# Expert loop of a two-layer mixture of experts: rotating PSUM banks for turned rows, turned activations and outputs

**Profile.** The page is one execution under the profiler, slowest core; times in us unless marked ns, Lnnn a source line. Parts: engine busy times, 40 slices in busy tenths (PEclk is TensorE's granted clock), DMA queues, the critical chain, the costliest instruction groups (busy, mean ns, idle before and its releaser), DMA issues. The chain is left out here.

```text
span 1369.2 us, 27015 instructions
## 1 busy us (share of the span) xinstructions
PE 1230.8 (90%) x8148; PEld 904.2 (66%) x8148; DVE 935.5 (68%) x2002; ACT 784.9 (57%) x2230; POOL 848.8 (62%) x911
## 2 busy tenths in 40 slices
PE   7699999838999999999999999999998779999990
PEld 5488888725666665666666666666665648888880
DVE  5675333247888888888888888888887577533335
ACT  5455665516656665666665566566556555555552
POOL 5267776516766767667667667667666246766652
PEclk8899999958999999999999999999999889999995
DMA  9311111122121222221122121122121431111116
GB/s 306 107 41 46 49 48 46 38 62 47 47 49 46 47 62 47 47 63 37 43 62 47 47 62 45 45 52 48 47 47 32 147 110 40 46 47 48 47 39 189
DMA packets 86473, 86.44 MB, mean 63 GB/s; under 512 B 10496, under 2 KB 77056, under 8 KB 85824
## 3 DMA queue, kind: packets, MB, share of 16 engines
q1 hardware_dynamic: 73024, 63.99, 17.5%
q0 software_dynamic: 9088, 18.63, 4.8%
q10 hardware_dynamic: 4224, 2.10, 0.5%
HBM read 35.53 MB, written 15.60 MB: 37 GB/s over the span
## 5 line engine op out<-in xcount | busy, mean ns | idle before, releaser
L1371 POOL TENSOR_SCALAR at_prob<-at_prob,at_rec 128x128 f32<-128x128 f32 (+3 forms) x256 | 315.4, 1237 | 233.7 <-DVE at_rec L1541 232.5
L1624 ACT ACTIVATE at_prob<-at_s,at_nb 128x128 f32<-128x128 f32 (+3 forms) x512 | 265.4, 526 | 63.7 <-DVE at_nb L1533 59.6
L1633 ACT ACTIVATE at_probT<-at_pt 128x128 f32<-128x128 f32 (+3 forms) x256 | 104.9, 436 | 235.4 <-PE at_pt L1464 235.4
L1533 DVE TENSOR_REDUCE at_nb<-at_s 128x2 f32<-128x256 f32 (+3 forms) x256 | 208.6, 816 | 10.5 <-PE at_s L1450 10.5
L1000 DVE TENSOR_TENSOR f_hid<-f_b,f_silu 128x512 f32<-128x512 f32 x142 | 98.1, 691 | 170.0 <-PE f_b L886 146.9
L844 POOL DMA_INDIRECT f_xb<-xn_dram,f_source x142 | 147.8, 1041 | 86.7 <-issue 40.5
L853 POOL DMA_INDIRECT ys_dram<-f_y,f_target x142 | 140.0, 986 | 93.6 <-issue 58.6
L1464 PE MATMUL at_pt<-ident,at_prob 128*128 128x128 f32 x1280 | 184.6, 276 | 14.2 <-POOL at_prob L1371 9.7
L1445 PE MATMUL at_s<-at_KT,at_QT 64*128 64x128 f32 (+3 forms) x1024 | 175.7, 462 | 5.2 <-DMA at_KT<-at_R 3.8
L1365 POOL TENSOR_TENSOR at_R<-at_turned 128x512 f32<-128x512 f32 x128 | 159.6, 1266 | 30.7 <-DVE at_turned L1527 30.7
L1527 DVE TENSOR_TENSOR at_turned<-at_pj,rope 128x1024 f32<-128x1024 f32 x122 | 148.8, 1220 | 39.7 <-PE at_pj L1411 39.6
(11 more groups left out here) (261 smaller groups left out, 2144.7 us busy)
## 6 DMA issues: line engine op xcount, KB each, us to landing
at_QT<-at_R SPq DMA_DIRECT2D x128, 128.0 KB, 2.3
at_KT<-at_R SPq DMA_DIRECT2D x128, 128.0 KB, 2.4
f_gate<-gate_t SPq DMA_DIRECT2D x16, 256.0 KB, 4.7
f_up<-up_t SPq DMA_DIRECT2D x16, 256.0 KB, 6.3
xn_dram<-f_xn SPq DMA_DIRECT2D x16, 256.0 KB, 4.3
f_down<-down_t SPq DMA_DIRECT2D x2, 2048.0 KB, 8.1
at_got<-ys_dram SPq DMA_DIRECT2D x16, 256.0 KB, 3.4
f_got<-ys_dram SPq DMA_DIRECT2D x16, 256.0 KB, 5.1
```

The costliest lines, as they stand in the source:

```text
L1371: pool.tensor_scalar(w, w, rec[:, q, 1:2], None, ALU.mult).then_inc(probB_ready, 1)
L1533: dve.tensor_reduce(nb[:, q, :], s_bank[q % 2][:, :, 0:(q + 1) * P], axis=AX, op=ALU.max, negate=True).then_inc(nb_ready, 1)
L1624: act.activation(prob[q][:, h, :], s_bank[q % 2][:, h, 0:n], ACT.Exp, bias=nb[:, q, h:h + 1], scale=1.0, accum_out=sums[:, q, h:h + 1]).th ...
```

**Timings so far.**

- median of 3 runs: 1371.36 us (1368.59 to 1371.57)
- the profiled execution's own time: 1371.61 us
- span of the profiled execution: 1369.2 us
- PE busy: 1230.8 us (90%)
- DVE busy: 935.5 us (68%)
- ACT busy: 784.9 us (57%)
- POOL (GpSimd) busy: 848.8 us (62%)
- mean granted TensorE clock: 0.959 of full speed

**Computes.**

```python
def _L0_ffn_ref(hidden_states, router_w, gate_w, up_w, down_w):
    x = hidden_states.reshape(-1, h)
    router_logits = x @ router_w.T
    top_vals, top_idx = jax.lax.top_k(router_logits, TOPK)
    routing_weights = jax.nn.softmax(top_vals, axis=-1)
    combine = jnp.sum(jax.nn.one_hot(top_idx, E, dtype=x.dtype) * routing_weights[..., None], axis=1)
    out = jnp.zeros_like(x)
    for e in range(E):
        g = x @ gate_w[e].T
        u = x @ up_w[e].T
        y = jax.nn.silu(g) * u @ down_w[e].T
        out = out + combine[:, e:e + 1] * y
    return out.reshape(b, s, h)
...
    x = x + 0.5 * _L0_ffn_ref(_layernorm(x, axis=-1), ...)
    x = x + _L0_attn_ref(_layernorm(x, axis=-1), L0_attn_W_qkv, L0_attn_W_out)
    x = x + 0.5 * _L0_ffn_ref(_layernorm(x, axis=-1), ...)
```

**Change tried.** The three kinds of small results no longer have banks of their own. Banks 4 to 7 are handed out in a ring, in the order in which TensorE fills them, and each fill first waits until the reader of what the bank held four fills earlier is done (`free`). The token counts (step 3) and the four parts of the finding (steps 12 to 15) take turns in the same ring, with a bank of their own each. Therefore they are taken out of PSUM otherwise: the counts after the product of step 3 and not ahead of the low part; the found places in four parts, one at the end of each of the steps 12 to 15 (a copy and three additions), where one reduction over all four stood ahead of the low part in step 15. A new semaphore, `taken`, counts these five instructions.

```diff
--- before.py
+++ after.py
...
@@ -456,17 +458,27 @@
         for m in range(c * count, (c + 1) * count):
             one = pe.matmul(bank, self.at_spot[:, m, :], self.named[:, m, 0:2 * cols],
                             start=(m == first), stop=(m == last))
-        if c == 3:
+        if r == 1 or c == 3:
             one.then_inc(self.psum, 1)
 
-    def take_found(self, dve, r, bank):
-        cols, link = self.cols[r], self.link
-        dve.wait_ge(self.psum, self.FOUND[r])
-        if r == 0:
-            link(dve.tensor_copy(self.found[:, :, cols.start:cols.stop], bank.rearrange("p (a c) -> p a c", a=2)))
+    def take_found(self, dve, bank):
+        cols, link = self.cols[0], self.link
+        dve.wait_ge(self.psum, self.FOUND[0])
+        link(dve.tensor_copy(self.found[:, :, cols.start:cols.stop], bank.rearrange("p (a c) -> p a c", a=2)))
+
+    def take_counts(self, dve, bank):
+        dve.wait_ge(self.psum, self.COUNTED[1])
+        dve.tensor_copy(self.counts[:, :, :].rearrange("p a c -> p (a c)"), bank).then_inc(self.taken, 1)
+        dve.wait_ge(self.taken, 1)
+
+    def take_later(self, dve, c, bank):
+        later = self.later_found[:, :, :].rearrange("p a c -> p (a c)")
+        dve.wait_ge(self.psum, self.FOUND[1] + c)
+        if c == 0:
+            dve.tensor_copy(later, bank).then_inc(self.taken, 1)
         else:
-            link(dve.tensor_reduce(self.later_found[:, :, :].rearrange("p a c -> p (a c)"),
-                                   bank.rearrange("p (q x) -> p x q", q=4), axis=AX, op=ALU.add))
+            dve.tensor_tensor(later, bank, later, ALU.add).then_inc(self.taken, 1)
+        dve.wait_ge(self.taken, 2 + c)
 
     def join_found(self, dve):
 
...
@@ -782,7 +794,7 @@
         hid = [sb(f"hid{k}", [P, F], ctx=work) for k in range(2)]
         hidT = [sb(f"hidT{k}", [P, FC, P], ctx=work) for k in range(2)]
         y = [sb(f"y{r}", [P, P], ctx=work) for r in range(AHEAD)]
-        gate_bank, up_bank, hid_bank, x_bank, y_bank = bank[0:2], bank[2:4], bank[4:6], bank[6], bank[7]
+        gate_bank, up_bank = bank[0:2], bank[2:4]
 
         xb_in = [sem(f"xb_in{k}") for k in range(AHEAD)]
         xt_psum = sem("xt_psum2")
...
@@ -809,14 +821,11 @@
             all_hi = sem("all_hi")
             all_lo = sem("all_lo")
 
-
         COUNT_AT = 3
         FIND_AT = 12
         TAKE_AT = FIND_AT + 3
         LATER = E * (NB - LEAD)
-        later_counts = x_bank[:, P:P + 2 * LATER]
         QUARTER = 2 * len(routing.cols[1])
-        later_found = x_bank[:, P:P + 4 * QUARTER]
 
         def has(j, d):
 
...
@@ -825,6 +834,35 @@
         def uses(j, r):
 
             return (j - r) // AHEAD
+
+
+
+
+        hid_bank, x_bank, y_bank, count_bank, found_bank = {}, {}, {}, {}, {}
+        filled = [None] * 4
+        turn = 0
+
+        def next_bank(of, j, reader, value):
+            nonlocal turn
+            of[j] = bank[4 + turn % 4], filled[turn % 4]
+            filled[turn % 4] = reader, value
+            turn += 1
+
+        for j in range(-1, BLOCKS + 3):
+            if has(j, -2):
+                next_bank(hid_bank, j - 2, hidT_ready, j - 1)
+            if j == COUNT_AT:
+                next_bank(count_bank, 0, routing.taken, 1)
+            if FIND_AT <= j <= TAKE_AT:
+                next_bank(found_bank, j - FIND_AT, routing.taken, 2 + j - FIND_AT)
+            if has(j, 1):
+                next_bank(x_bank, j + 1, xlo_ready, j + 2)
+            if has(j, -3):
+                next_bank(y_bank, j - 3, y_ready, j - 2)
+
+        def free(pe, of, j):
+            if of[j][1] is not None:
+                pe.wait_ge(*of[j][1])
 
         with nc.Block() as block:
 
...
@@ -871,8 +909,8 @@
                 def turn_rows(j, r):
                     pe.wait_ge(xb_in[r], 16 * uses(j, r) + 16)
 
-                    wait(pe, xlo_ready, j)
-                    pe.transpose(x_bank[:, 0:P], xb[r][:, :], ident[:, :]).then_inc(xt_psum, 1)
+                    free(pe, x_bank, j)
+                    pe.transpose(x_bank[j][0][:, 0:P], xb[r][:, :], ident[:, :]).then_inc(xt_psum, 1)
 
                 def project(j, k, e):
                     pe.wait_ge(xlo_ready, j + 1)
...
@@ -888,19 +926,19 @@
 
                 def turn_hidden(j, k):
                     pe.wait_ge(hid_ready, j + 1)
-                    wait(pe, hidT_ready, j - 1)
+                    free(pe, hid_bank, j)
                     for c in range(FC):
-                        one = pe.transpose(hid_bank[k][:, c * P:(c + 1) * P], hid[k][:, c * P:(c + 1) * P],
+                        one = pe.transpose(hid_bank[j][0][:, c * P:(c + 1) * P], hid[k][:, c * P:(c + 1) * P],
                                            ident[:, :])
                     one.then_inc(hidT_psum, 1)
 
                 def project_down(j, k, e):
                     pe.wait_ge(hidT_ready, j + 1)
-                    wait(pe, y_ready, j)
+                    free(pe, y_bank, j)
                     if j == 0:
                         pe.wait_ge(down_in, 16)
                     for c in range(FC):
-                        one = pe.matmul(y_bank[:, 0:P], hidT[k][:, c, :],
+                        one = pe.matmul(y_bank[j][0][:, 0:P], hidT[k][:, c, :],
                                         down[:, bass.ds(e, 1), c, :].rearrange("p a d -> p (a d)"),
                                         start=(c == 0), stop=(c == FC - 1))
                     one.then_inc(y_psum, 1)
...
@@ -919,12 +957,11 @@
                         if has(j, -2):
                             turn_hidden(j - 2, k)
                         if j == COUNT_AT:
-                            pe.wait_ge(xlo_ready, j + 1)
-                            routing.count_tokens(pe, 1, later_counts[:, 0:LATER], later_counts[:, LATER:2 * LATER])
+                            free(pe, count_bank, 0)
+                            routing.count_tokens(pe, 1, count_bank[0][0][:, 0:LATER], count_bank[0][0][:, LATER:2 * LATER])
                         if FIND_AT <= j <= TAKE_AT:
-                            pe.wait_ge(xlo_ready, j + 1)
-                            c = j - FIND_AT
-                            routing.find(pe, 1, c, later_found[:, c * QUARTER:(c + 1) * QUARTER])
+                            free(pe, found_bank, j - FIND_AT)
+                            routing.find(pe, 1, j - FIND_AT, found_bank[j - FIND_AT][0][:, 0:QUARTER])
                         if has(j, 1):
                             turn_rows(j + 1, (j + 1) % AHEAD)
                         if has(j, -3):
...
@@ -940,19 +977,19 @@
                         act.wait_ge(hidT_psum, j - 1)
 
                         wait(act, y_psum, j - 3)
-                        act.activation(hidT[k][:, :, :], hid_bank[k][:, :].rearrange("p (c q) -> p c q", q=P),
+                        act.activation(hidT[k][:, :, :], hid_bank[j - 2][0][:, :].rearrange("p (c q) -> p c q", q=P),
                                        ACT.Copy).then_inc(hidT_ready, 1)
                     if has(j, 1):
                         act.wait_ge(xt_psum, j + 2)
 
                         wait(act, gu_psum, 2 * (j - 1) + 2)
-                        act.activation(xt[1 - k][:, 0, :], x_bank[:, 0:P], ACT.Copy).then_inc(xhi_ready, 1)
+                        act.activation(xt[1 - k][:, 0, :], x_bank[j + 1][0][:, 0:P], ACT.Copy).then_inc(xhi_ready, 1)
                     if has(j, -3):
                         act.wait_ge(y_psum, j - 2)
 
                         b = (r + 1) % AHEAD
                         wait(act, y_out[b], 16 * uses(j - 3, b))
-                        act.activation(y[b][:, :], y_bank[:, 0:P], ACT.Copy).then_inc(y_ready, 1)
+                        act.activation(y[b][:, :], y_bank[j - 3][0][:, 0:P], ACT.Copy).then_inc(y_ready, 1)
                     if has(j, 0):
                         act.wait_ge(gu_psum, 2 * j + 1)
                         wait(act, hid_ready, j - 1)
...
@@ -985,13 +1022,7 @@
                     k = r % 2
                     if has(j, 1):
                         dve.wait_ge(xhi_ready, j + 2)
-                        if j == COUNT_AT:
-                            dve.wait_ge(routing.psum, Routing.COUNTED[1])
-                            routing.link(dve.tensor_copy(routing.counts[:, :, :].rearrange("p a c -> p (a c)"),
-                                                         later_counts))
-                        if j == TAKE_AT:
-                            routing.take_found(dve, 1, later_found)
-                        dve.tensor_tensor(xt[1 - k][:, 1, :], x_bank[:, 0:P], xt[1 - k][:, 0, :].bitcast(F32),
+                        dve.tensor_tensor(xt[1 - k][:, 1, :], x_bank[j + 1][0][:, 0:P], xt[1 - k][:, 0, :].bitcast(F32),
                                           ALU.subtract).then_inc(xlo_ready, 1)
                     if has(j, 0):
                         dve.wait_ge(silu_ready, j + 1)
...
@@ -1010,6 +1041,7 @@
                         routing.both_of(dve, 1)
                         routing.gaps(dve)
```

(6 more changed lines are left out.)

**Forecast.** TensorE was taken to bound the expert loops, without slack. Waits of 2.0 + 2.0 + 0.8 + 0.8 + 0.95 = 6.6 us, less 0.2, gave 6.4 a loop; 1371.4 + 12.8 = 1384.2 us, range 1380 to 1388.

**Outcome.** New time over old: 1.0095, so slower.

The changed kernel takes 1382.35 us (median of 10 runs), the kernel before 1370.94 us in the same series: a ratio of 1.0095 with a 95% interval of 1.0078 to 1.0112, that is 11 us slower. One of the ten runs of the kernel before took 2421.84 us; without it the median is 1370.88. The profiled execution has a span of 1381.7 us against 1369.2.

A forecast was written before the change was run, and what follows sets the result against it.

The forecast's parts named there:

- TensorE has no hole in a steady step: Expert loop: TensorE sets the pace at 2.84 us a step, without slack, so added waits all reach the end.
- The rival: Steady steps: hidden TensorE bank stalls removed in 142 steps, 11 us gained against stalls half as long, 1366 us; faster 0.04.
- TensorE waits for no bank: Expert loop: TensorE waits for no PSUM bank, so looser waits remove almost nothing in the steady steps.
- The two long waits: Steps 13 and 14: the finding waits for product, spots and the copy of a found part, 2.0 us each.
- The three short waits: Steps 15 (finding) and 16 (turned rows), 0.8 us each; step 4, turned rows behind the copy of counts, 0.95 us.
- What the ring removes: At the counts: about 0.2 us a loop recovered; almost nothing in the steady steps.
- The sum: Both loops: 6.6 us of waits less about 0.2 recovered, 6.4 a loop, 12.8 us in all, 1384.2 us.

**Why the prediction was right, and where it missed.**

**The main cause.** The changed kernel is 11 us slower because VectorE empties the banks of the counts and of the found parts at the very end of its step, while TensorE needs those banks again at the beginning of the next one. TensorE waits for them five times a loop, for 5.5 us, and everything behind it in its program order comes later. With the taking instructions moved ahead of the low part of the turned rows, and everything else of the change left as it is, the kernel took 1365.6 us against 1370.6 us before: the whole loss is gone, though the rotation and the added VectorE instructions (three a loop) are still there. With the late taking alone, on the old banks, and TensorE made to wait for it in the same five places, it took 1385.6 us. The rotation of the banks costs nothing by itself; what costs is that a late reader's bank is due for the next fill. What late taking would cost if TensorE did not have to wait for it was not run.

**TensorE has no hole in a steady step.** Predicted: its pace of 2.84 us sets the loop, so that each wait added to it is added to the time. That held: the steady step has the same 2.84 us after the change, and the five added waits appear in full as later products. The rival, that the rotation removes hidden waits in each of the steps and gains 5 us, falls with the same 2.84 us. Predicted too was that TensorE waits for no bank; that holds in the steady steps, but not in two steps beside the routing and not at the end of the loops (see below).

**The two long waits.** Predicted: 2.0 us each in steps 13 and 14, where TensorE's finding (eight matmuls that look up the places of tokens) waits until VectorE has done the product, 1.22 us of spots (the table that the next finding reads) and a copy. Measured: the copy took 0.24 us and the steps grew by 1.94 and 1.89 us. Taking the part ahead of the spots cut each by about 1.15 us and brought the kernel to 1377.8 us, so the spots' share is shown as well.

**The three short waits.** Predicted: 0.8 us in step 15 (finding), 0.8 us in step 16 (turned rows) and 0.95 us in step 4 (turned rows behind the copy of the counts). Step 15 grew by 0.77 us. The other two were sized too small: step 16 grew by 1.15 us and step 4 by 1.3 us. Their waits were as forecast (0.8 and 1.0 us late at the turned rows), but there the wait stands ahead of one lone transpose, and the matmuls behind it restarted slowly. In step 4 the projection down started 0.33 us after the turned rows, where it starts 0.11 us after them in the steady stream, and the first gate matmul came 0.32 us later than that wait alone explains. Step 16 has the same 0.32 us. Where the wait stood ahead of the eight matmuls of the finding, at most 0.09 us came on top. The Trainium skill ("TensorE: Matmul & The Clock Gate", section "Step-by-step: what each phase is for") says that weight loads are pulled ahead of matmuls in flight. The trace of the changed kernel agrees in the steady stream, where the next weight load starts together with the turned rows (both at 182.81 us); in step 4 it starts only 0.32 us after them. Why is not shown.

**What the ring removes.** Predicted: about 0.2 us a loop from the rotation of the four banks, at the counts. This is the step that failed, in place and in size. At the counts nearly nothing came back: the counting matmuls waited 0.47 us before and wait 0.64 us after, and the product of that block comes 0.04 us earlier. They also read the token marks that VectorE had finished 0.15 us before they started after the change, so those marks, and not a bank, probably hold them there. The ring removes 0.45 us between first and last product, in steps where VectorE finishes the preceding low part late: in steps 6 and 20 the turned rows come 0.12 and 0.29 us earlier in their step and the product 0.12 us each; the rest, mostly in steps 7 and 11, was not followed up. It removes another 1.16 us at the end of each loop, where three outputs follow one another through one bank and the last two had to wait for the copy of the one before. I had read the waits of the steady steps and of the counts, and not the end. The trace of the kernel before had that wait, 0.61 us on the last projection down. With the last two outputs of each loop put into free banks, nothing else changed, the stretch from the last product to the last copy of outputs fell from 4.85 to 3.69 us, just as with the ring. The kernel's time did not tell that run from no change (1368.33 us against 1369.25). The Trainium skill ("Perfetto Trace Analysis", section "Matmuls") advises to rotate independent matmul groups through different PSUM banks. The traces agree where groups follow closely, at the end of the loop (1.16 us), and show no gain in the steady step (2.84 us in both kernels), where VectorE was done with the bank of the turned rows 1.55 us ahead.

**The sum.** Predicted 6.4 us a loop, 12.8 in all, 1384.2 us; measured 11.4 us more, 1382.35 us. The waits cost 7.05 us a loop and not 6.6, the ring gives back 0.45 in the loop and up to 1.2 at its end and not 0.2: two errors that partly cancel, so that the sum came out closer than its terms. 2 x (7.05 - 0.45 - 1.16) = 10.9 us, close to what was measured. The kernel with the ring and early taking gains 5.0 us by its times (2.6 to 6.9), where the parts shown add up to 3.2. In the traces, 4.6 us apart, the other 1.4 lie outside these stretches (ahead of the first product, between the loops and behind the last copy), and are not explained.

**What to carry to other kernels.**

In a ring of buffers the reader's place in its own program counts as much as the depth of the ring: where the bank is due again in the next step, the instruction that empties it belongs ahead of every long piece of side work, since the engine that fills in program order waits for it there. Before banks are shared, list for each fill who frees the bank and when, above all for the rare steps that make one fill more than the others. And look for bank waits at the end of a loop, where the work between two fills of the same bank is gone, and not only in its steady steps.

**What the runs showed of the hardware.**

A wait of TensorE ahead of a single 128x128 transpose cost about 0.3 us more than the wait itself (step 4: 0.98 us of delay at the transpose, 1.30 us at the first gate matmul; step 16: 0.81 and 1.13 us), while a wait ahead of eight short matmuls cost at most 0.09 us more (steps 13 to 15: 1.86, 1.86 and 0.73 us of delay at the first of them, 1.95, 1.87 and 0.78 us at the first gate matmul). Why was not tested.
